# First attention: exponentials head by head on ScalarE from PSUM, with the minimum as bias

**Profiler page.** One profiled execution on the slowest core, in us unless ns is written; L12 is line 12 of the kernel. 1 busy time (PEld: TensorE's weight loads), 2 busy tenths in 40 slices (PEclk: granted clock), 3 DMA queues, 4 the chain that ended last, 5 costly groups with the idle time before them and its releaser, 6 DMA issues. The chain is left out here.

```text
span 1210.6 us, 21455 instructions
## 1 busy us (share of the span) xinstructions
PE 915.9 (76%) x7784; PEld 763.3 (63%) x7784; DVE 681.3 (56%) x1560; ACT 454.3 (38%) x847; POOL 415.9 (34%) x395
## 2 busy tenths in 40 slices
PE   0793388888875433999927999999999999907776
PEld 0452277677764332888716999898998999803343
DVE  3409588999874620212224566666666665537865
ACT  0223245455542251111113445445454554317621
POOL 2008444444432464700024344353444432110024
PEclk9976689999985555999965999999999999957767
DMA  9300000000004213545200000000000000000002
GB/s 186 106 1 0 1 2 2 0 0 0 0 1 148 84 38 104 188 153 176 89 19 10 1 11 4 7 10 0 8 0 8 5 1 1 1 0 1 1 24 51
DMA packets 33076, 43.54 MB, mean 36 GB/s; under 512 B 8944, under 2 KB 27394, under 8 KB 33028
## 3 DMA queue, kind: packets, MB, share of 16 engines
q1 hardware_dynamic: 23536, 33.67, 9.4%
q0 software_dynamic: 8256, 8.34, 2.7%
q10 hardware_dynamic: 1236, 0.91, 0.3%
HBM read 34.21 MB, written 9.04 MB: 36 GB/s over the span
## 5 line engine op out<-in xcount | busy, mean ns | idle before, releaser
L1556 DVE TENSOR_TENSOR ta_o_lo<-ps,ta_o_hi 128x552 fp32r<-128x552 f32 x128 | 93.7, 732 | 138.6 <-ACT ta_o_hi L1418 138.6
L1418 ACT ACTIVATE ta_o_hi<-ps 128x552 fp32r<-128x552 f32 x128 | 81.4, 636 | 211.3 <-PE ps L1347 211.3
L1364 PE MATMUL ps<-ta_o_hi,tied_w_hi 128*128 128x276 f32 x512 | 155.1, 303 | 0.4 <-DVE ta_o_lo L1556 0.4
L1366 PE MATMUL ps<-ta_o_hi,tied_w_lo 128*128 128x276 f32 x512 | 148.4, 290 | 0.0
L1365 PE MATMUL ps<-ta_o_lo,tied_w_hi 128*128 128x276 f32 x512 | 148.4, 290 | 0.0
L1682 POOL TENSOR_TENSOR ta_e<-ta_e,ta_rc 69x552 f32<-69x552 f32 x64 | 71.0, 1109 | 157.0 <-DVE ta_rc L1544 156.8
L706 POOL TENSOR_TENSOR at_e<-at_e,at_rc 69x552 f32<-69x552 f32 x64 | 69.5, 1106 | 96.3 <-DVE at_rc L656 96.3
L1364 PEld LDWEIGHTS ps<-ta_o_hi,tied_w_hi 128*128 128x128 f32 x512 | 96.8, 189 | 6.6 <-issue 6.1
L1365 PEld LDWEIGHTS ps<-ta_o_lo,tied_w_hi 128*128 128x128 f32 x512 | 97.1, 190 | 0.0
L1366 PEld LDWEIGHTS ps<-ta_o_hi,tied_w_lo 128*128 128x128 f32 x512 | 96.8, 189 | 0.0
L1345 PE MATMUL ps<-ta_at_hi,ta_xhi 69*128 69x276 f32 x256 | 78.3, 306 | 6.7 <-DVE ta_at_lo L1549 3.8
(11 more groups left out here) (248 smaller groups left out, 2178.5 us busy)
## 6 DMA issues: line engine op xcount, KB each, us to landing
w<-in_L_ffn_W SPq DMA_DIRECT2D x16, 1024.0 KB, 8.0
ex_tied_w<-in_L_attn_weight POOLq DMA_DIRECT2D x4, 1024.0 KB, 9.3
img_hi<-in_x SPq DMA_DIRECT2D x4, 576.0 KB, 11.7
expert_rows<-zero SPq DMA_DIRECT2D x4, 552.0 KB
ex_x<-expert_rows SPq DMA_DIRECT2D x8, 276.0 KB
expert_outputs<-ex_y SPq DMA_DIRECT2D x8, 276.0 KB
img_lo<-in_x SPq DMA_DIRECT2D x2, 576.0 KB, 18.4
out<-H SPq DMA_DIRECT2D x8, 144.0 KB
```

What stands on the lines that cost most here:

```text
L1364: pe.matmul(o, w_hi, o_hi, start=(g == 0 and t == 0), stop=False)
L1366: x = pe.matmul(o, w_lo, o_hi, start=False, stop=(g == 3 and t == 7))
L1418: return act.activation(dst, src, ACT.Copy)
L1556: dve.tensor_tensor(r(ol), vb[:, :, 0:CW].rearrange("p j (h t) -> p j h t", h=4), r(oh), ALU.subtract).then_inc(s_ol, 1)
```

**Old kernel.**

| | us |
|---|---|
| median of 3 runs | 1213.73 (1211.93 to 1215.57) |
| the profiled execution, its own time | 1212.33 |
| its span in the trace | 1210.6 |
| busy over the span: PE, DVE, ACT, POOL | 915.9, 681.3, 454.3, 415.9 |
| a pair of the first attention, 250 to 264 us | 13.66 |
| an output copy of 276 columns by ACT (L558) | 0.39 |

**Computes.**

```python
h = jnp.concatenate([h, txt], axis=1)                      # (32, 69, 256)
h = h + attn(layernorm(h), w_qkv, w_proj, b_proj)
# attn: 16 heads of 16 features
qkv = jnp.einsum('bnc,cd->bnd', x, w_qkv)                  # -> q, k, v per head
attn = jnp.einsum('bhqd,bhkd->bhqk', q, k) * 16 ** (-0.5)
attn = softmax(attn, axis=-1)
out = jnp.einsum('bhqk,bhkd->bhqd', attn, v)
return jnp.einsum('bnc,cd->bnd', out, w_proj) + b_proj
```

**Patch.** The scores come out negated: the factor -1/4 goes into the copy of Q. DVE takes the minimum of each row of the negated scores (which is the largest score, negated) for two banks at a time. ACT takes the exponential of each head by itself, straight from PSUM, with scale -1 and the minimum as bias, and writes it to SBUF. A unit is now what lies in two banks, so its heads are others; V's heads and the output copy follow. On ACT the exponentials of a unit stand between the copies, unit by unit. On PE the next scores move to behind the first turning of each sample, and the projection of the pair before stands behind them; the turning back stands behind the first weighing, and DVE adds it ahead of the next minima.

```diff
--- before.py
+++ after.py
@@ -362,14 +362,15 @@
         s_full = [sem(f"s_at_bank_full{i}") for i in range(2)]
         s_drained = [sem(f"s_at_bank_drained{i}") for i in range(2)]
         s_kd = sem("s_at_kd")
-        s_S, s_mx, s_sub, s_exp, s_sum, s_rc, s_nrm = (
-            sem(f"s_at_{n}") for n in ("scores", "max", "sub", "exp", "sum", "recip", "norm"))
+        s_S, s_mx, s_exp, s_sum, s_rc, s_nrm = (
+            sem(f"s_at_{n}") for n in ("scores", "least", "exp", "sum", "recip", "norm"))
         s_T, s_te, s_PV, s_xa = (sem(f"s_at_{n}") for n in ("turned", "turned_sb", "pv", "out_sb"))
         sc = k.ps[:, 0:4, 0:2 * W2T]
         tb = k.ps[0:NT, 4:6, 0:CW]
         vb = k.ps[:, 4:6, CW:CW + W2T]
         mb = [k.bank[6], k.bank[7]]
         LAST = PAIRS - 1
+        NEG = -HD ** -0.5
 
         HT, Q, K, V, PROJ, BACK = range(6)
         BANK = {HT: 0, K: 0, PROJ: 0, Q: 1, V: 1, BACK: 1}
@@ -457,7 +458,7 @@
                 pe.wait_ge(s_kd, i * 2 + (q + 1))
                 n = unit(i, q, 2 * j)
                 if not (isinstance(n, int) and n == 0):
-                    pe.wait_ge(s_sub, n)
+                    pe.wait_ge(s_exp, n)
                 t = NT * j
                 for m in range(2):
                     for r in range(4):
@@ -484,7 +485,7 @@
                     for c in range(2):
                         for r in range(4):
                             x = pe.matmul(vb[HP * r:HP * r + HP, m, NT * c:NT * c + NT],
-                                          k.vp[q][:, j, 8 * m + 4 * c + r, :],
+                                          k.vp[q][:, j, 8 * c + 4 * m + r, :],
                                           ets[m][:, CW * c + NT * r:CW * c + NT * r + NT], start=True, stop=True)
                 x.then_inc(s_PV, 1)
 
@@ -510,28 +511,27 @@
                 ni, nq = after(i, q)
                 bi, bq = before(i, q)
                 turn(i, q, 0, 0)
+                scores(i, q, 1)
                 if prev:
                     project(bi, bq, use(i, q, PROJ))
-                drained(pe, FIRST[V, 0] if isinstance(i, int) and (i, q) == (0, 0) else use(bi, bq, V))
                 turn(i, q, 0, 1)
                 if nxt:
                     values(nq, use(i, q, V))
+                drained(pe, FIRST[V, 0] if isinstance(i, int) and (i, q) == (0, 0) else use(bi, bq, V))
                 weigh(i, q, 0)
-                if nxt:
-                    scores(ni, nq, 0)
                 if prev:
                     back(bq, use(i, q, PROJ), use(i, q, BACK))
                 turn(i, q, 1, 0)
                 if two_on:
                     turn_tokens(i + 1, q, use(i, q, HT))
+                if nxt:
+                    drained(pe, FIRST[Q, 1] if isinstance(i, int) and (i, q) == (0, 0) else use(bi, bq, Q))
+                    scores(ni, nq, 0)
                 turn(i, q, 1, 1)
                 if two_on:
                     drained(pe, use(i, q, HT))
                     heads_of(q, Q, use(i, q, Q))
                 weigh(i, q, 1)
-                if nxt:
-                    drained(pe, FIRST[Q, 1] if isinstance(i, int) and (i, q) == (0, 0) else use(bi, bq, Q))
-                    scores(ni, nq, 1)
                 if two_on:
                     heads_of(q, K, use(i, q, K))
 
@@ -546,7 +546,6 @@
                     values(0, FIRST[V, 0])
                     drained(pe, FIRST[Q, 0])
                     scores(0, 0, 0)
-            scores(0, 0, 1)
             all_pairs(pe, pair)
             end = (PAIRS // 2, 0)
             project(LAST // 2, 1, use(*end, PROJ))
@@ -557,9 +556,10 @@
             def copy(dst, src):
                 return act.activation(dst, src, ACT.Copy)
 
-            def to_sb(dst, u):
+            def to_sb(dst, u, scale=1.0):
                 b = filled(act, u)
-                copy(dst[:].rearrange("p c t -> p (c t)"), b[:, 0:2 * W2T]).then_inc(s_drained[u[0]], 1)
+                act.activation(dst[:].rearrange("p c t -> p (c t)"), b[:, 0:2 * W2T], ACT.Copy,
+                               scale=scale).then_inc(s_drained[u[0]], 1)
 
             def with_bias(dst, u):
                 b = filled(act, u)
@@ -567,11 +567,16 @@
                     x = act.activation(dst[:, e, :], b[:, W2T * e:W2T * e + W2T], ACT.Identity, bias=k.bo[:, e:e + 1])
                 x.then_inc(s_drained[u[0]], 1)
 
-            def exps(i, q, j):
-                for m in range(2):
-                    e = eb[2 * j + m]
-                    act.wait_ge(s_sub, unit(i, q, 2 * j + m) + 1)
-                    act.activation(e[:], e[:], ACT.Exp, scale=HD ** -0.5).then_inc(s_exp, 1)
+            def exps(i, q, j, a):
+                u = 2 * j + a
+                act.wait_ge(s_mx, unit(i, q, u) + 1)
+                for c in range(2):
+                    for h in range(4):
+                        g, o = h // 2, 2 * c + h % 2
+                        x = act.activation(eb[u][:, NT * (4 * c + h):NT * (4 * c + h) + NT],
+                                           sc[0:NT, 2 * a + g, NT * o:NT * o + NT], ACT.Exp, scale=-1.0,
+                                           bias=mx[u][:, 4 * g + o:4 * g + o + 1])
+                x.then_inc(s_exp, 1)
 
             def turned(i, q, j, m):
                 act.wait_ge(s_T, unit(i, q, 2 * j + m) + 1)
@@ -579,34 +584,38 @@
 
             def out_heads(i, q, j):
                 act.wait_ge(s_PV, sample(i, q, j) + 1)
-                copy(oT[q][:, :, NT * j:NT * j + NT].rearrange("p (m c) t -> p m c t", m=2),
+                copy(oT[q][:, :, NT * j:NT * j + NT].rearrange("p (c m) t -> p m c t", m=2),
                      vb.rearrange("p m (c t) -> p m c t", c=2)).then_inc(s_xa, 1)
 
             def pair(i, q, prev, nxt, two_on):
                 ni, nq = after(i, q)
                 bi, bq = before(i, q)
                 turned(i, q, 0, 0)
+                exps(i, q, 1, 0)
                 turned(i, q, 0, 1)
-                exps(i, q, 1)
                 if prev:
                     with_bias(pT[bq], use(i, q, PROJ))
+                exps(i, q, 1, 1)
                 out_heads(i, q, 0)
                 turned(i, q, 1, 0)
                 if two_on:
                     to_sb(hT[q], use(i, q, HT))
+                if nxt:
+                    exps(ni, nq, 0, 0)
                 turned(i, q, 1, 1)
                 if nxt:
-                    exps(ni, nq, 0)
+                    exps(ni, nq, 0, 1)
                 out_heads(i, q, 1)
                 if two_on:
-                    to_sb(qT[q], use(i, q, Q))
+                    to_sb(qT[q], use(i, q, Q), NEG)
                     to_sb(kT[q], use(i, q, K))
 
             for q in range(2):
                 to_sb(hT[q], FIRST[HT, q])
-                to_sb(qT[q], FIRST[Q, q])
+                to_sb(qT[q], FIRST[Q, q], NEG)
                 to_sb(kT[q], FIRST[K, q])
-            exps(0, 0, 0)
+            for a in range(2):
+                exps(0, 0, 0, a)
             all_pairs(act, pair)
             with_bias(pT[1], use(PAIRS // 2, 0, PROJ))
 
@@ -631,29 +640,21 @@
                                           rs[q][:, j:j + 1], ALU.subtract, ALU.mult)
                 x.then_inc(s_hn, 1)
 
-            def less_max(i, q, j):
-                for m in range(2):
-                    u = 2 * j + m
-                    n = unit(i, q, u)
-                    if m == 0:
-                        dve.wait_ge(s_S, sample(i, q, j) + 1)
-                    s = sc[0:NT, :, W2T * m:W2T * m + W2T].rearrange("p r (e t) -> p r e t", e=2)
-                    x = mx[u][:].rearrange("p (r e) -> p r e", r=4)
-                    dve.tensor_reduce(x, s, X, ALU.max).then_inc(s_mx, 1)
-                    dve.wait_ge(s_mx, n + 1)
-                    e = eb[u][:].rearrange("p (r e t) -> p r e t", r=4, e=2)
-                    dve.tensor_tensor(e, s, x.unsqueeze(3).broadcast_to([NT, 4, 2, NT]),
-                                      ALU.subtract).then_inc(s_sub, 1)
-
-            def sums(i, q, j):
-                for m in range(2):
-                    u = 2 * j + m
-                    n = unit(i, q, u)
-                    dve.wait_ge(s_exp, n + 1)
-                    dve.tensor_reduce(sm[u][:], eb[u][:].rearrange("p (h t) -> p h t", h=8), X,
-                                      ALU.add).then_inc(s_sum, 1)
-                    dve.wait_ge(s_sum, n + 1)
-                    dve.reciprocal(rc[u][:], sm[u][:]).then_inc(s_rc, 1)
+            def least(i, q, j):
+                dve.wait_ge(s_S, sample(i, q, j) + 1)
+                for a in range(2):
+                    dve.tensor_reduce(mx[2 * j + a][:].rearrange("p (r h) -> p r h", r=2),
+                                      sc[0:NT, 2 * a:2 * a + 2, :].rearrange("p r (h t) -> p r h t", h=4),
+                                      X, ALU.min).then_inc(s_mx, 1)
+
+            def sums(i, q, j, a):
+                u = 2 * j + a
+                n = unit(i, q, u)
+                dve.wait_ge(s_exp, n + 1)
```

(20 more changed lines are left out.)

**Effect.** Run time went up by 0.79%.

The changed kernel takes 1223.28 us (median, 1221.99 to 1223.65), against 1213.14 us before on the same chip: a ratio of 1.0079, 95% interval 1.0061 to 1.0097. It is slower by some 10 us. The profiled execution took 1223.47 us, with a span of 1221.7 us.

What follows compares the result with a forecast made beforehand. A ring of waits through ACT was taken as the bound: turnings, scores, minima, exponentials, copies, bias addition and hand-overs made 13.95 us per pair, 0.3 above today's 13.66, or 4 us over the stage; forecast 1217 us, range 1201 to 1236.

Steps and rivals of the forecast that it cites:

- a pair: Two samples in the first attention, repeating every 13.66 us before the change, 16 times; forecast at 13.95 us.
- The sign: Whole kernel: slower, forecast at 1217 us, with a chance of 0.47.
- the chances: Whole kernel: 0.31 faster, 0.22 the same, 0.47 slower.
- the sum: First attention, per pair: turnings, scores, minima, exponentials, copies, bias addition and hand-overs added up to 13.95 us.
- The length of a block of exponentials: ACT, first attention: eight small exponentials, 0.20 to 0.22 us each when queued, hold ACT 1.7 us; four blocks take 6.8.
- The bounds of 1202 and 1236 us: Whole kernel: about 1202 us if small exponentials issue every 0.18 us, PE then the bound; about 1236 at 0.25 us.
- The ring of waits: First attention: a closed chain of waits through ACT, not summed busy time, sets the period at 13.95 us per pair.
- the projection, moved behind the scores: PE, first attention: its new place was claimed to cost nothing on the chain of waits.
- the scores' banks: First attention: they come free only after the exponentials, no longer after the subtraction; ACT's queue there also holds PSUM copies.

**Why the prediction was right.**

**The main cause.** The exponentials head by head hold ACT 1.75 us per unit of eight heads. With one exponential over 552 columns per unit (0.63 us, the minimum not taken off) and all else as changed, the kernel took 1197.75 us, 1.5% less than the kernel before on its chip, where the changed kernel is 0.8% slower; the time of a pair fell from 13.79 to 12.40 us. With two heads per exponential that share one minimum (1.16 us a block) it was 12.84 us and 1205.71 us. The new order of work was the same in all three, so it is not what tells them apart. It is needed, too: the same exponentials head by head in the old order took 1317.28 us. With the old exponentials the new order is a loss of its own, 1241.68 us.

**Slower, at 1217 us in a range of 1201 to 1236.** The kernel took 1223.28 us, 10 us more than before, where 3 to 4 were forecast. The sign and the range held, the size was too small. Part of this is luck: the chances leaned only a little to slower (0.47, against 0.31 for faster), the range was 35 us wide, and the terms behind the sum came out otherwise. A pair was forecast to grow by 0.3 us and grew by 0.13, so the steady passes gave less than was forecast; the start of the stage, its end and what lies outside it, for which the sum had no term, gave the rest.

**The length of a block of exponentials.** It was put at 1.7 us, from two bias additions over 138 columns in 0.62 us less 69 columns at 0.84 ns each. Eight measured 1.75 us, 0.20 us from one to the next, and the instruction behind them starts 1.60 to 1.62 us after their first. (The bounds of 1202 and 1236 us were worked out with eight intervals of 0.18 and 0.25 us to a block.) The Trainium skill, "ScalarE: Activation LUTs", section "What ACT_TABLE_LOAD costs", gives an activation with a bias from memory 280 ns and 0.833 ns per column. That would be 337 ns for 69 columns, an estimate; the trace agrees, with a mean of 333. Its overlap of 93 ns between neighbours would make a block about 2.05 us, an estimate; the trace has 1.75, and the measurement decides.

**The ring of waits instead of busy time.** The prediction summed the ring through both samples' turnings, scores, minima, four blocks of exponentials and ACT's copies to 13.95 us. The trace has 13.79 us, and but for one place each of these steps starts as the one before it ends. At that place the sum was right by luck. It let the ring run through the first block of exponentials and said that the projection, moved behind the scores, costs nothing on it. The copy behind that block in fact starts when PE, through with scores, projection (2.16 us) and a turning, ends that turning (256.71 us, the copy at 256.75), 1.79 us after the block began. With one exponential over 552 columns per unit it is 1.79 us as well, so that block's length does not count; PE's own work there merely takes about as long. DVE's busy time fell from 45.25 to 33.38 us of 50 and brought nothing, as was argued. The single exponentials over 552 columns show that the room was there: with the same instructions on DVE and short blocks a pair takes 12.40 us, and PE, busy 46.59 of 50 us, is the bound.

**One link was named wrongly.** It was said that the scores' banks, which come free only after the exponentials, decide. In the changed kernel PE idled 0.1 us in the whole stage in front of the scores. What closes the ring is the output copy behind the exponentials in ACT's queue: the next turning shares its banks, and starts at 259.89 us, right behind the copy's end at 259.83. It holds PE back only a little, since with the output copies moved to DVE a pair still took 13.75 us. In the old order the scores did wait for the exponentials, 0.98 and 1.65 us in the pair read, and that is what the new place of the scores on PE avoids. Nor do all four blocks count in full: from 1.75 to 1.16 us a block, the pair lost 0.95 us and not 4 x 0.59 = 2.4. The first block gave nothing, the second and the fourth 0.1 and 0.2 us before PE's own order of work was the longer, and the third, with the wait for its copy, 0.57 us.

**The term left out: PE's clock at the start.** The sum priced only the steady pair. The loop's eleven passes lost 1.3 us, but the start, up to the first addition of a projection, lost 4.1 us. PE waited 4.30 us for the first normalized unit (2.45 before), and the clock stood at half for 21 us of that part in place of 14. With one exponential over 552 columns per unit for the first sample alone the wait was 3.18 us, and the first projection came 2.8 us sooner, 1.1 of which is the shorter wait itself. The rest, 1.7 us, goes with the clock: up to that projection it stood at half for 15 us, and in the changed kernel for 21.5 (0.77 over 33.0 us, 0.70 over 35.85 us). The wait that is left over that of the kernel before, 0.73 us, comes with the new order, which took the second sample's scores (0.71 us) out of the gap. The Trainium skill, "TensorE: Matmul & The Clock Gate", section "What's actually happening", says that the slow state is the default and that activity releases it. The trace agrees at the start of the stage: the granted clock is 0.50 at 135 to 140 us, behind 26.99 us in which PE stood idle, and 1.00 at 145 to 150 us. The half-clock stretch from 153.26 us on stands behind the wait of 4.30 us. The one at 163 to 170 us (0.53) has only a wait of 0.67 us in front of it, and why the clock fell there stays open.

**What stays open.** Of the 11.1 us between the profiled spans, 0.8 lie before the stage and 3.7 behind it, in code that was not changed. The kernel before has runs of its own 6 us apart, and the profiled one was a short one from the routing on (832.1 us against 834.4 to 836.3 in all seven other profiles). Whether any of it belongs to the change was not settled. Nor was it settled how much moving the output copies off ACT would give: on DVE the next minima began 0.33 us after their scores (0.07 before the move), and the kernel took 1231.13 us.

**What to carry to other kernels.**

Before work is moved from a busy engine to an idle one, walk the ring of waits through the idle engine's queue. A block of short instructions there delays every copy that stands behind it, and the freed engine's time is then not collected. Count a block only where nothing else ends as late: one of the four here ran beside work of PE that took as long. Cutting one instruction into eight took 1.75 us against 0.63 here; a cut into four (1.16 us) left the kernel 0.7% faster than before, one into eight 0.8% slower. And price the start of a stage apart: with 1.9 us more of waiting it took 4.1 us more, part of it through the clock.

**What the runs showed of the hardware.**

A few half-clock microseconds can decide such a comparison, and they need not lie where the change is. With the first sample's exponentials short, the granted clock was 1.00 at 320 to 330 us and 0.66 at 330 to 340 us, in a loop whose passes are all alike and all have a wait of about 1 us in front of the second weighing. Ten runs of that kernel spread from 1215.03 to 1227.31 us. With the exponentials in the old order the granted clock stayed at 0.67 through the stage, although PE was busy 41.93 of 50 us (250 to 300 us), and a pair took 20.5 us. A projection took 3.90 us at a granted clock of 0.53 (356.67 us in the kernel before) against 2.10 at full clock.
